# First attention: the turn of 52 of 64 units' probabilities, from TensorE to VectorE's 32x32 blocks and transfers within SBUF

### What is the reference?

```python
def reference(x, ctx_4096, ...):
    ...
    def _L1_xattn_ref(latents, context, Wq, Wk, Wv, Wo):
        ...
        N_HEADS = 32
        HEAD_DIM = 128
        N_KV_HEADS = 4
        N_GROUPS = N_HEADS // N_KV_HEADS
        b, q_len, _ = latents.shape
        kv_len = q_len + context.shape[1]
        hidden_states = jnp.concatenate([context, latents], axis=1)
        q = (latents @ Wq).reshape(b, q_len, N_KV_HEADS, N_GROUPS, HEAD_DIM)
        k = (hidden_states @ Wk).reshape(b, kv_len, N_KV_HEADS, HEAD_DIM)
        v = (hidden_states @ Wv).reshape(b, kv_len, N_KV_HEADS, HEAD_DIM)
        scale = 1.0 / math.sqrt(HEAD_DIM)
        scores = jnp.einsum('bqhgd,bkhd->bhgqk', q, k) * scale
        attn = jax.nn.softmax(scores.astype(jnp.float32), axis=-1).astype(q.dtype)
        out = jnp.einsum('bhgqk,bkhd->bqhgd', attn, v)
        out = out.reshape(b, q_len, N_HEADS * HEAD_DIM)
        return out @ Wo
    ...
    x = x + _L0_xattn_ref(_layernorm(x, axis=-1), ctx_4096, ...)
    x = x + _L0_ffn_ref(_layernorm(x, axis=-1), ...)
    x = x + _L1_xattn_ref(_layernorm(x, axis=-1), ctx_4096, L1_xattn_Wq, L1_xattn_Wk, L1_xattn_Wv, L1_xattn_Wo)
    x = x + _L1_ffn_ref(_layernorm(x, axis=-1), ...)
    x = x + _L2_xattn_ref(_layernorm(x, axis=-1), ctx_4096, ...)
    x = x + _L2_ffn_ref(_layernorm(x, axis=-1), ...)
    x = x + _L3_xattn_ref(_layernorm(x, axis=-1), ctx_4096, ...)
    x = x + _L3_ffn_ref(_layernorm(x, axis=-1), ...)
    return x
```

### What was edited?

For the first 52 units (26 pairs of one head's two halves) TensorE's turns are dropped. VectorE turns the 32x32 blocks of a unit's probabilities in SBUF (TV). For each pair 16 transfers from SBUF to SBUF, issued by the SP queue, move the blocks to the partitions where they belong (SH, into one of four buffers). Three units later ScalarE copies each half of the landed pair into the high part; GpSimd subtracts the low part of one half and VectorE that of the other (PH). The product with the values is now done per pair, with 256 columns (PV), behind its transfers. The last 12 units keep the turns on TensorE, into other buffers. There are three probability buffers instead of two, and the loads and splits of the weights and the projections are placed anew among the units; the output weights are loaded in two halves. The core of the diff:

```diff
+UNITS = 8 * GROUPS
+SHUFFLED = 26
+BLOCK = 32
...
+    for n in range(UNITS // 2 - 2):
+        at(work, 2 * n + 7 if n < SHUFFLED else 2 * n + 2, [("PV", n)])
...
+    for u in range(UNITS - 2):
+        n = u // 2
+        out += [("S", u + 2)]
+        if n < SHUFFLED:
+            out += [("TV", u), *([("SH", n)] if u % 2 else [])]
+        else:
+            out += [("T", u)]
+        out += [*pieces.get(u, []), ("X", u + 2)]
+        if 0 <= u - 4 < 2 * SHUFFLED:
+            out += [("PH", (u - 4) // 2, u % 2)]
+        out += [*work.get(u, []), ("R", u + 2)]
...
-            PT = [pair(scope, f"PT{i}", [P, KVT, PAIR * SQ]) for i in range(2)]
+            turned_32 = [sb(scope, f"turned_32_{i}", [P, 4, 2, KVT, BLOCK]) for i in range(2)]
+            PT_raw = [sb(scope, f"PT{i}_raw", [P, 4, 2, KVT, BLOCK]) for i in range(4)]
+            PT_hi = [sb(scope, f"PT{i}_hi", [P, 4, 2, KVT, BLOCK], F32R) for i in range(2)]
             VX = pair(scope, "VX", [P, KVT, D])
             KX = [pair(scope, f"KX{i}", [P, KV]) for i in range(2)]
             QX = pair(scope, "QX", [P, 2, PAIR * SQ])
-            prob = [sb(scope, f"prob{i}", [P, KV]) for i in range(2)]
+            prob = [sb(scope, f"prob{i}", [P, KV]) for i in range(3)]
...
+            last_turned = pair(scope, "last_turned", [P, KVT, SQ])
+            PT_lo = [sb(scope, f"PT{i}_lo", [P, 4, 2, KVT, BLOCK], F32R) for i in range(4)]
...
+        def columns_of(n, part, kt):
+
+            if n < SHUFFLED:
+                t = PT_lo[n % 4][:, :, :, kt, :] if part else PT_hi[n % 2][:, :, :, kt, :]
+                return t.rearrange("p a u q -> p u a q")
+            return pair_parts(n)[part][:, kt, :]
...
+                elif k == "PV":
+                    multiplied[step[1]] = c.at("g_full", 1)
...
+                elif k == "SH":
+                    n = step[1]
+                    sp.wait_ge(sem("tv"), c.at("tv"))
+                    if n >= 4:
+                        sp.wait_ge(sem("g_full"), multiplied[n - 4])
+                    for r in range(4):
+                        for a in range(4):
+                            b = (a + r) % 4
+                            sp.dma_start(PT_raw[n % 4][b * BLOCK:b * BLOCK + BLOCK, a, :, :, :], turned_32[n % 2][a * BLOCK:a * BLOCK + BLOCK, b, :, :, :])\
+                                .then_inc(sem(f"dma_sh{n % 4}"), 16)
...
+                    if block == 2 and n < SHUFFLED:
+                        pe.wait_ge(sem("ph_lo"), split_at[n, 0])
+                        pe.wait_ge(sem("ph_low"), split_at[n, 1])
+                    else:
+                        pe.wait_ge(sem("t_done"), turned_at[2 * n + 1])
...
+                        for kt in range(KVT):
+                            m = mm3(g[:, 0:SQ], over(VX, lambda t: t[:, kt, kv * HD:kv * HD + HD]), tuple(columns_of(n, part, kt) for part in range(2)),
+                                    kt == 0, kt == KVT - 1)
+                        m.then_inc(sem("g_full"), 1)
+                        return
...
+                    if block == 2 and u - 3 in turned_at:
+                        act.wait_ge(sem("tv"), turned_at[u - 3])
...
+                elif k == "PH":
+                    _, n, half = step
+                    act.wait_ge(sem(f"dma_sh{n % 4}"), 16 * 16 * (n // 4 + 1))
+                    if n >= 2:
+                        act.wait_ge(sem("g_full"), multiplied[n - 2])
+                    at = slice(2 * half, 2 * half + 2)
+                    copy(PT_hi[n % 2][:, at, :, :, :], PT_raw[n % 4][:, at, :, :, :], ACT.Copy).then_inc(sem("ph_hi"), 1)
...
+                    u = step[1]
+                    n = u // 2
+
+                    dve.wait_ge(sem("p_ready"), c.at("p_ready", -1))
+                    if n >= 2:
+                        dve.wait_ge(sem(f"dma_sh{(n - 2) % 4}"), 16 * 16 * ((n - 2) // 4 + 1))
+                    nc.vector.transpose(turned_32[n % 2][:, :, u % 2, :, :].rearrange("p a k q -> p k a q"),
+                                        probs(block, u)[:, :].rearrange("p (k a q) -> p k a q", a=4, q=BLOCK)).then_inc(sem("tv"), 1)
...
+                elif k == "PH" and step[2]:
+                    _, n, half = step
+                    dve.wait_ge(sem("ph_hi"), c.at("ph_hi", 1))
+                    at = slice(2 * half, 2 * half + 2)
+                    tt_(PT_lo[n % 4][:, at, :, :, :], PT_raw[n % 4][:, at, :, :, :], f32(PT_hi[n % 2][:, at, :, :, :]), ALU.subtract)\
+                        .then_inc(sem("ph_low"), 1)
...
+                elif k == "PH" and not step[2]:
+                    _, n, half = step
+                    pool.wait_ge(sem("ph_hi"), c.at("ph_hi", 1))
+                    at = slice(2 * half, 2 * half + 2)
+                    lo_part(PT_lo[n % 4][:, at, :, :, :], PT_raw[n % 4][:, at, :, :, :], PT_hi[n % 2][:, at, :, :, :]).then_inc(sem("ph_lo"), 1)
```

More of the change, by code:

```diff
@@ L202, in adds @@
         return {"t_full": 2, "t_done": 2, "hi": 2}
+    if k == "TV":
+        return {"tv": 1}
+    if k == "SH":
+        return {f"dma_sh{step[1] % 4}": 16 * 16}
+    if k == "PH":
+        return {"ph_hi": 1, ("ph_low" if step[2] else "ph_lo"): 1}
+    if k == "WO":
+        return {f"dma_o{step[2]}": 16}
     if k == "GU":
@@ L287, in attention1_steps, with out_weights @@
 def attention1_steps():
-    units = 8 * GROUPS
-    per_kv = units // KV_HEADS[2]
+    per_kv = UNITS // KV_HEADS[2]
+    def out_weights(j, i):
+        return split(("B", "w_o2", j), 4)[2 * i:2 * i + 2]
     def brought(load, n):
@@ L296, in brought @@
         return [[("W", load), *parts[0:2]], *[parts[i:i + 2] for i in range(2, 2 * n, 2)]]
[L298 to L304, removed]
-           ("S", 0), ("S", 1), ("X", 0), ("R", 0), ("X", 1), ("R", 1), ("V", CT, 0), ("q", 0, 1)]
@@ L306, in attention1_steps @@
[L306 to L340, removed]
@@ L342, in attention1_steps, with projected, at @@
-    return out + [("W", ("B", "w_ex", 1)), ("W", ("A", "w_ex", 2)), ("T", units - 2), ("Wo", 0), ("T", units - 1), ("Wo", 1), ("PV", 2 * GROUPS - 1),
-                  ("Wo", 2), ("bn", 3, 0), ("Wo", 3), ("xn", 3, 0), ("bn", 3, 1)]
+    def projected(j, half):
+        return [("Wo", 2 * half, 2 * j + half), ("Wo", 2 * half + 1, 2 * j + half)]
+    pieces, work = {}, {}
+    def at(table, u, steps):
+        table.setdefault(u, []).extend(steps)
+    for i, part in enumerate(brought(("A", "w_q2", 1), 4)):
+        at(pieces, i, part)
@@ new lines, in attention1_steps @@
+    for j in range(GROUPS - 2):
+        for i, part in enumerate(brought(("A", "w_q2", j + 2), 4)):
+            at(pieces, 8 * j + 7 + i, part)
+    for i, part in enumerate(brought(("A", "w_ex", 0), 4)):
+        at(pieces, 55 + i // 2, part)
+    for j in range(GROUPS):
+        first = 4 if j == 0 else 59 if j == GROUPS - 1 else 8 * j + 5
+        second = 6 if j == 0 else 57 if j == GROUPS - 2 else 61 if j == GROUPS - 1 else 8 * j + 11
+        for i, u in enumerate((first, first + 1, second, second + 1)):
+            at(pieces, u, out_weights(j, i))
+            if j + 1 < GROUPS and i % 2:
+                at(pieces, u, [("WO", j + 1, i // 2)])
@@ new lines, in attention1_steps @@
+    at(work, 0, [("V", CT + 1, 0)])
+    at(work, 1, [("K", 1, 1)])
+    for g in range(2, KV_HEADS[2]):
+        at(work, per_kv * (g - 1) + 11, [("K", g, 0)])
+        at(work, per_kv * (g - 1) + 13, [("K", g, 1)])
+    for j in range(GROUPS - 1):
+        at(work, 8 * j + 4, [("q", j + 1, 0)])
+        at(work, 8 * j + 6, [("q", j + 1, 1)])
+    for j in range(GROUPS - 1):
+        at(work, 8 * j + 10, projected(j, 0))
+        at(work, 59 if j == GROUPS - 2 else 54 if j == GROUPS - 3 else 8 * j + 16, projected(j, 1))
@@ new lines, in attention1_steps @@
+    at(work, UNITS - 3, projected(GROUPS - 1, 0))
+    for n in range(UNITS // 2 - 2):
+        at(work, 2 * n + 7 if n < SHUFFLED else 2 * n + 2, [("PV", n)])
+    out = [("begin",), ("V", 0, 0), ("V", 1, 0), *turned(2), ("V", 2, 0), ("K", 0, 1), ("q", 0, 0), ("V", 3, 0), ("WO", 0, 0), ("WO", 0, 1),
+           ("S", 0), ("S", 1), ("X", 0), ("R", 0), ("X", 1), ("R", 1), ("V", CT, 0), ("q", 0, 1)]
+    for u in range(UNITS - 2):
[9 more added lines that the diff above has]
+        out += [*work.get(u, []), ("R", u + 2)]
@@ L346, in experts_steps @@
+    last = UNITS // 2 - 1
+    return out + [("T", UNITS - 2), *pieces[UNITS - 2], ("W", ("B", "w_ex", 1)), ("W", ("A", "w_ex", 2)), ("PV", last - 1), ("T", UNITS - 1), ("PV", last),
+                  ("Wo", 2, 2 * GROUPS - 1), ("bn", 3, 0), ("Wo", 3, 2 * GROUPS - 1), ("xn", 3, 0), ("bn", 3, 1)]
 def experts_steps():
@@ L522, in build_program @@
             QX = pair(scope, "QX", [P, 2, PAIR * SQ])
-            prob = [sb(scope, f"prob{i}", [P, KV]) for i in range(2)]
+            prob = [sb(scope, f"prob{i}", [P, KV]) for i in range(3)]
+        with ExitStack() as scope:
+            sb(scope, "under_turned", [P, 5 * SLOT])
+            last_turned = pair(scope, "last_turned", [P, KVT, SQ])
```

(62 more changed lines are left out.)

### What does the profiler show before the change?

The page is one execution under the profiler, slowest core; times in us unless marked ns, Lnnn a source line. Parts: engine busy times, 40 slices in busy tenths (PEclk is TensorE's granted clock), DMA queues, the critical chain, the costliest instruction groups (busy, mean ns, idle before and its releaser), DMA issues.

```text
span 648.4 us, 10324 instructions; the slowest of 8 cores (644.0 to 648.4 us)
## 1 busy us (share of the span) xinstructions
PE 621.5 (96%) x3910; PEld 517.5 (80%) x3910; DVE 435.9 (67%) x810; ACT 332.5 (51%) x765; POOL 87.1 (13%) x106
## 2 busy tenths in 40 slices
PE   7899999999999999999999999999999999998986
PEld 3699779888888988889888768897978698886543
DVE  6777646877777777766868667754655577786424
ACT  3556526656565656655666534524755455543110
POOL 1100001212122212211212200000111110210000
PEclk8799999999999999999999999999999999999888
DMA  8555610302021111111120307496765556626700
GB/s 236 171 179 170 206 63 1 119 12 97 35 75 58 66 65 66 66 66 66 51 80 1 129 6 255 167 279 185 248 195 194 164 179 227 211 98 222 187 0 9
DMA packets 20224, 79.49 MB, mean 123 GB/s; under 512 B 2448, under 2 KB 7824, under 8 KB 13776
## 3 DMA queue, kind: packets, MB, share of 16 engines
q1 hardware_dynamic: 20176, 78.84, 38.0%
HBM read 78.70 MB, written 0.13 MB: 122 GB/s over the span
## 4 chain that ended last, share of the span: by engine, by line
PE 72%; DVE 14%; issue 6%; ACT 5%; DMA 2%; POOL 0%; SPq 0%; POOLq 0%; ACTq 0%; DVEq 0%
PE banks L779 16%; PE banks L780 16%; PE banks L781 16%; PE banks L1033 7%; PE banks L787 6%; PE banks L791 3%; PE banks L989 2%; PE banks L1103 2%; DVE w_A_lo L1547 2%; DVE nbias L1572 2%; DVE PT_lo L1401 1%; PE banks L1067 1%; DVE w_B_lo L1547 1%; DMA raw_B<-in_w_v 1%; PE banks L1124 1%
## 5 line engine op out<-in xcount | busy, mean ns | idle before, releaser
L1786 POOL TENSOR_SCALAR prob<-prob,rinv 128x768 f32<-128x768 f32 x80 | 76.0, 950 | 355.9 <-DVE rinv L1576 355.9
L1350 ACT ACTIVATE PT_hi<-banks 128x384 fp32r<-128x384 f32 x160 | 69.9, 490 | 44.5 <-PE banks L1033 44.3
L1343 ACT ACTIVATE prob<-banks,nbias 128x768 f32<-128x768 f32 x80 | 72.4, 905 | 31.3 <-DVE nbias L1572 30.6
L1401 DVE TENSOR_TENSOR PT_lo<-banks,PT_hi 128x384 fp32r<-128x384 f32 x160 | 81.2, 550 | 7.3 <-ACT PT_hi L1350 7.2
L1572 DVE TENSOR_REDUCE nbias<-banks 128x1 f32<-128x768 f32 x80 | 75.2, 942 | 0.0
L1033 PE MATMUL banks<-ident,prob 128*128 128x128 f32 x480 | 66.9, 275 | 3.5 <-DVE PT_lo L1401 2.1
L1033 PEld LDWEIGHTS banks<-ident,prob 128*128 128x128 f32 x480 | 53.4, 139 | 9.5 <-issue 5.6
L779 PE MATMUL banks<-KX_hi,QX_hi 128*128 128x512 f32 (+1 forms) x160 | 55.5, 347 | 0.0
L780 PE MATMUL banks<-KX_lo,QX_hi 128*128 128x512 f32 (+1 forms) x160 | 54.1, 338 | 0.0
L781 PE MATMUL banks<-KX_hi,QX_lo 128*128 128x512 f32 (+1 forms) x160 | 53.9, 337 | 0.0
L779 PE MATMUL banks<-PT_hi,VX_hi 128*128 128x512 f32 (+1 forms) x144 | 52.7, 366 | 0.0
(11 more groups left out here) (299 smaller groups left out, 1540.1 us busy)
## 6 DMA issues: line engine op xcount, KB each, us to landing
raw_A<-in_w_q SPq DMA_DIRECT2D x10, 1024.0 KB, 5.9
raw_B<-in_w_o SPq DMA_DIRECT2D x8, 1024.0 KB, 6.0
scale<-in_scale_w SPq DMA_DIRECT2D x6, 1024.0 KB, 7.1
raw_A<-in_w_ex SPq DMA_DIRECT2D x4, 1024.0 KB, 6.1
raw_B<-in_w_ex SPq DMA_DIRECT2D x4, 1024.0 KB, 6.5
raw_F<-in_w_o SPq DMA_DIRECT2D x4, 1024.0 KB, 9.0
raw_G<-in_w_o SPq DMA_DIRECT2D x4, 1024.0 KB, 8.5
raw_A<-in_w_gu SPq DMA_DIRECT2D x6, 512.0 KB, 4.1
```

What stands on the lines that cost most here:

```text
L1343: copy(probs(block, u)[:, :], S[u % 2], ACT.Exp, bias=nbias[:, u % 4:u % 4 + 1], accum_out=rsum[:, u % 4:u % 4 + 1]).then_inc(sem("exp"), 1)
L1350: copy(turned_probs(block, u, 0, half), src, ACT.Copy).then_inc(sem("hi"), 1)
L1401: tt_(dst, src, f32(hi_), ALU.subtract).then_inc(sem(done), 1)
L1786: nc.gpsimd.tensor_scalar(p[:, :], p[:, :], rinv[:, u % 4:u % 4 + 1], 1.0, ALU.mult, ALU.mult)\
```

### What were the times without the change?

| what | value |
|---|---|
| time, median of 3 runs | 650.45 us (lowest 649.16) |
| span of the profiled execution | 648.4 us on the slowest core, 644.0 us on the fastest |
| TensorE busy, whole span | 621.5 us (96%) |
| VectorE busy | 435.9 us (67%) |
| ScalarE busy | 332.5 us (51%) |
| GpSimd busy | 87.1 us (13%) |
| chain that ended last | TensorE 72%, VectorE 14%, issue 6%, ScalarE 5%, transfers 2% |
| transfers | 79.49 MB, mean 123 GB/s |

### Did it help?

Slower: a run takes 24.7% more time than it did.

The changed kernel takes 809.51 us (median of 5 runs) against 650.45 us before: a ratio of 1.247, with a 95% interval of 1.243 to 1.251. One of the five runs of either kernel was slow, with a die at a lower clock, and the ratio compares the means of the other four. The profiled execution has a span of 807.7 us on its slowest core.

A forecast was written before the change was run, and what follows sets the result against it. TensorE was taken to bound the first attention, with VectorE as long after the change. With waits, units would go from 4.2 to about 3.8 us: 52 x 0.4 = 21 us, 650 - 21 = 629 us, range 612 to 653.

The forecast's parts named there:

- The step that failed: First attention's transfers: 786 KB per pair of units add some 110 GB/s to 71 at a share of 0.20; they fit.
- the transfers' latency: First attention: the new transfers' latency lies ahead of ScalarE, in program order; no size of its own given.
- The strongest other way: Rival on VectorE's block turn: twice the reduction (1.9 us), VectorE 4.4 us per unit, 660 us; chance of slower 0.18.
- VectorE's and GpSimd's terms: First attention, per unit: VectorE comes to 3.4 us from about 3.05; GpSimd's subtraction and scaling take about 1.9 us.
- TensorE's: First attention: TensorE, busy throughout at 4.2 us per unit, would come down to 3.4 to 3.5 us.
- the price of the six turns: TensorE's six turns per unit, removed for 52 of 64 units: 0.67 us by weight loads, 0.83 us by matmuls.
- The gain: First attention: units go from 4.2 to about 3.8 us, 52 x 0.4 = 21 us gained; at best 35 to 43.

### Why was the prediction wrong?

It foretold 629 us (612 to 653) and faster; the kernel takes 809.51 us, 24.7% more than before.

**The main cause, in two halves.** The blocks that VectorE turns are put in place by 16 transfers per pair of units, all issued by one queue, 416 in all. First, every transfer holds that queue about 0.6 us (0.63 at 48 KB, 0.58 at 1 MB). Sixteen per pair of units are 10 us, more than the 8.6 us in which the kernel before did a whole pair (34.2 us per eight units). Second, the query weights' load stands in the same queue behind the pairs' transfers, and ScalarE's split of it follows in the same unit: ScalarE waited up to 24 us for it, and everything behind ScalarE too; its six waits come to 141.8 us. With the load moved three units ahead and all 16 transfers kept, the kernel took 726.5 us; with four transfers of the same bytes (blocks left in their partitions) and the load in its place, 712.7 us; with both, 650.7 us against 648.7 before in the same set of runs. The two overlap: alone they are worth 83 and 97 us, together 159.

**The step that failed** is the one on the transfers: 786 KB per pair add 110 GB/s to a share of 0.20, so "they fit". The bytes did fit: in eight or four transfers, and with the load moved, the same bytes left the kernel at the time of before. What was missing from the sum is the number of transfers, 416, times the time that one issue takes; the sum had no term for it. The Trainium skill ("DMA: Bandwidth & Descriptors", Issuing engines are not separate DMA queues) says that the time to initiate a transfer is "usually small relative to the DMA itself". In this trace it is not small: 0.63 us of issue stand beside 2.0 us to landing, and in one queue the issues add up where the landings overlap. The prediction did say that the transfers' latency lies ahead of ScalarE in program order, but it gave that no time of its own (0.35 us per unit stand for all waits together), and did not see that the weights' load would stand behind the transfers.

**The strongest other way was the wrong one.** It had the block turn at twice the reduction and 660 us. The block turn took 970 ns beside a reduction of 944.

**VectorE's and GpSimd's terms held, TensorE's did not quite.** VectorE's subtraction of 768 columns was put at 0.95 us and took 0.96; its 3.4 us per unit came out at 3.5 in the kernel with four transfers and the load moved. GpSimd was given 1.9 us per unit and was busy 52.53 of 120 us there, 1.8 us per unit. TensorE was to come down to 3.4 to 3.5 us; it was busy 112.92 of those 120 us, 3.8 per unit. A part of this is the price of the six turns, put at 0.67 to 0.83 us by the busy time of their weight loads or matmuls. In the timeline of the kernel before (start us, us, what), the next matmul starts 0.57 us after the first of six turns, while they are still recorded as running:

```profile
212.10 0.82 PE L1033 MATMUL banks<-ident,prob 128*128 128x128 f32 x6
212.67 0.48 PE L787 MATMUL banks<-w_B_hi,OX_hi 128*128 128x512 f32 x1
```

**The gain was mis-sized too.** The turns' removal was to bring a unit from 4.2 to 3.8 us. With both causes taken away it came from 4.28 to 4.03 (eight units from 34.2 to 32.2 us), and the chain of waits runs, unit by unit, either through TensorE or through a ring of exponential, copies, subtraction, reciprocal and reduction over ScalarE and VectorE that took 4.02 us in the unit looked at. Of the 21 us foretold for the 52 units some 15 came: the lead at the 53rd unit was 15.7 us, 0.8 of it there from the first. The last 12 units, which keep their turns and had no term in the sum, gave 17 us back, so that even then the time was not below before: ratio 1.004 (1.001 to 1.008). Why they did stays open.

### What carries over to other kernels?

Count the transfers of a queue, not only their bytes: number times the time of one issue, set against the period in which they must go out, is a bound like that of any engine. A queue that gains a wait for an engine's progress holds every later load too, so look at what stands behind it, and issue that earlier than the step that needs it. When each of two repairs alone leaves the kernel slow, each may hide behind the other: try both together before looking for a third cause.

### What was not expected of the hardware?

One issue took 0.63 us back to back for 48 KB (32 rows), 0.62 for 96 KB and 0.60 for 192 KB, (a group's time by its number), and 0.58 for a 1 MB load in the same row of issues. A load right behind another load took 0.43 us, and the load of 1 MB alone in its queue 0.33 us before. So in this case the time goes by the transfer and not by its bytes, and is longer where another went just ahead.
